# A graph layer's node loop: two candidate banks, ScalarE writes the candidate's biases into PSUM, and TensorE's stages in another order

### What is the reference?

```python
h = jnp.concatenate([x[row], x[col]], axis=-1)
msgs = jax.nn.silu(h @ W1.T + b1) @ W2.T + b2
agg = segment_sum(msgs, row) / (cnt + 1e-08)
gi = agg @ w_ih.T + b_ih
gh = x @ w_hh.T + b_hh
r = sigmoid(i_r + h_r); z = sigmoid(i_z + h_z)
n = tanh(i_n + r * h_n)                 # the candidate
x_new = (1.0 - z) * n + z * x
out = layernorm(x + gamma * (x_new - mu) / sqrt(var + 1e-05) + beta)
```

### What was edited?

`b_n` becomes two banks used in turn; the mean's transposes go into the bank of the sums (`b_mean = b_sum`). ScalarE gets a stage `put_n`, which copies a 512-wide tile of the candidate's constant biases into the tile's bank ahead of the products; the bias matmul of the hidden half is left out, and the products add to what the bank holds. The input half keeps its bias matmul, whose rows now hold only the part made from b2. TensorE's stages stand in another order, with the spread one tile ahead and behind the sums.

```diff
+        n_wide = sb("n_wide", [P, 2 * D], F32)
...
+                    for k, row in enumerate((b_ih, b_hh)):
+                        sp.dma_start(n_wide[:, k * D:(k + 1) * D], row[2 * D:3 * D].rearrange("(a n) -> a n", a=1).to_broadcast([P, D])).then_inc(rows_placed, 16)
...
-            b_pre, b_sum, b_mean, b_n = banks[2:6]
+            b_pre, b_sum, b_n = banks[2], banks[3], banks[4:6]
+            b_mean = b_sum
...
+                    for bank in banks[4:6]:
+                        nc.tensor.matmul(bank[:, :], ones2[:, :], whh[0][:, 0, 0:2 * D], start=True, stop=True)
...
                     def hidden_candidate(u, c):
                         pe.wait_ge(S["xl_done"], XS * u + (c + 1))
-                        if c >= 1:
-                            pe.wait_ge(S["cand_in_done"], XS * u + c)
-                        nc.tensor.matmul(b_n[:, D:2 * D], ones2[:, :], hn_bias[:, :], start=True, stop=False)
-                        split_product(b_n[:, D:2 * D], *x_parts(c), whh, 2 * D, 3 * D, False, True).then_inc(S["hn_done"], 1)
+                        pe.wait_ge(S["n_put"], XS * u + (c + 1))
+                        split_product(b_n[c % 2][:, D:2 * D], *x_parts(c), whh, 2 * D, 3 * D, False, True, True).then_inc(S["hn_done"], 1)
...
                         if c >= 1:
-                            pe.wait_ge(S["mean_ready"], XS * u + c)
+                            pe.wait_ge(S["ml_done"], XS * u + c)
...
-                        nc.tensor.matmul(b_n[:, 0:D], bias_rows, gi_bias[:, 2 * D:3 * D], start=True, stop=False)
-                        split_product(b_n[:, 0:D], *mean_parts(c), wc, 2 * D, 3 * D, False, True).then_inc(S["n_done"], 1)
+                        nc.tensor.matmul(b_n[c % 2][:, 0:D], bias_rows, gi_bias[:, 2 * D:3 * D], start=False, stop=False, skip_group_check=True)
+                        split_product(b_n[c % 2][:, 0:D], *mean_parts(c), wc, 2 * D, 3 * D, False, True, True).then_inc(S["n_done"], 1)
...
-                        run(pe, ((0, spread_sources), (-1, transpose_mean), (0, hidden_gates), (-1, input_gates), (0, sum_messages),
-                                 (2, transposes), (0, hidden_candidate)), -2, NT + 1)
+                        run(pe, ((-1, transpose_mean), (0, hidden_gates), (-1, input_gates), (0, sum_messages), (1, spread_sources),
+                                 (0, hidden_candidate), (2, transposes)), -2, NT + 1)
...
+                    def put_n(u, c):
+
+                        if c >= 2:
+                            act.wait_ge(S["cand_in_done"], XS * u + (c - 1))
+                        nc.scalar.activation(b_n[c % 2][:, :], n_wide[:, :], ACT.Copy).then_inc(S["n_put"], 1)
...
-                        run(act, ((-1, mean_high), (1, x_high), (1, copy_sel_t), (0, silu), (-5, second_norm), (2, widen_sel), (-1, gates), (-1, candidate), (0, scale_sum)), -2, NT + 5)
+                        run(act, ((-1, mean_high), (1, x_high), (1, copy_sel_t), (0, silu), (-5, second_norm), (2, widen_sel), (0, put_n), (-1, gates), (-1, candidate), (0, scale_sum)), -2, NT + 5)
```

More of the change, by code:

```diff
@@ L95, in build @@
         gi_bias = sb("gi_bias", [P, 3 * D], F32R)
-        hn_bias = sb("hn_bias", [P, D], F32R)
+        n_wide = sb("n_wide", [P, 2 * D], F32)
         ones2 = sb("ones2", [P, P], F32R)
@@ L204, in _ @@
                     sp.wait_ge(rows_low, 1)
[L205 to L208, removed]
+                    sp.dma_start(gi_bias[2:3, 0:2 * D].bitcast(F32), c_high[:, 0:2 * D].bitcast(F32)).then_inc(rows_placed, 16)
+                    sp.dma_start(gi_bias[3:4, 0:2 * D].bitcast(F32), c_low[:, 0:2 * D].bitcast(F32)).then_inc(rows_placed, 16)
+                    for k, row in enumerate((b_ih, b_hh)):
+                        sp.dma_start(n_wide[:, k * D:(k + 1) * D], row[2 * D:3 * D].rearrange("(a n) -> a n", a=1).to_broadcast([P, D])).then_inc(rows_placed, 16)
                 @block.gpsimd
@@ L261, in _ @@
                     nc.vector.memset(ones2[:, :].bitcast(F32), 1.0)
-                    nc.vector.memset(hn_bias[:, :].bitcast(F32), 0.0)
                     nc.vector.memset(gi_bias[:, :].bitcast(F32), 0.0).then_inc(bias_cleared, 1)
@@ L804, in _ @@
                         nc.vector.tensor_tensor(further_i[:, 1, :], more_f[:, 1, :], more_f[:, 0, :], ALU.subtract).then_inc(further_done, 1)
-            names = ("slot_ready sel16_ready sel_ready selt_copied xt_done xh_done xl_done "
+            names = ("n_put slot_ready sel16_ready sel_ready selt_copied xt_done xh_done xl_done "
                      "pre_done pre_ready sum_done inv_done mean_ready mt_done mh_done ml_done hn_done rz_done n_done "
@@ L919, in transposes, with split_product @@
                         last.then_inc(S["xt_done"], 1)
-                    def split_product(bank, high, low, weight, a, z, first, last):
+                    def split_product(bank, high, low, weight, a, z, first, last, put=False):
                         n = 0
@@ L926, in split_product @@
                             for k in range(KC):
-                                mm = nc.tensor.matmul(bank, left(k), right[:, k, a:z], start=first and n == 0, stop=last and n == 5)
+                                mm = nc.tensor.matmul(bank, left(k), right[:, k, a:z], start=first and n == 0, stop=last and n == 5,
+                                                      skip_group_check=put)
                                 n += 1
@@ L1075, in _ @@
                     with act.If(rounds["ACT"] <= FAST):
-                        run(act, ((-1, mean_high), (1, x_high), (1, copy_sel_t), (0, silu), (-5, second_norm), (2, widen_sel), (-1, gates), (-1, candidate), (0, scale_sum)), -2, NT + 5)
+                        run(act, ((-1, mean_high), (1, x_high), (1, copy_sel_t), (0, silu), (-5, second_norm), (2, widen_sel), (0, put_n), (-1, gates), (-1, candidate), (0, scale_sum)), -2, NT + 5)
                     with act.Else():
-                        in_turn(act, (widen_sel, x_high, copy_sel_t, silu, further, scale_sum, mean_high, gates, candidate,
+                        in_turn(act, (widen_sel, put_n, x_high, copy_sel_t, silu, further, scale_sum, mean_high, gates, candidate,
                                       second_norm), further)
@@ L1114, in reset_gate @@
                         dve.wait_ge(S["n_done"], XS * u + (c + 1))
-                        nc.vector.scalar_tensor_tensor(out=u_sb[:, c % 2, :], in0=trz[:, c % 2, 0:D], scalar=1.0, in1=b_n[:, D:2 * D],
+                        nc.vector.scalar_tensor_tensor(out=u_sb[:, c % 2, :], in0=trz[:, c % 2, 0:D], scalar=1.0, in1=b_n[c % 2][:, D:2 * D],
                                                        op0=ALU.add, op1=ALU.mult).then_inc(S["u_done"], 1)
@@ L1121, in candidate_input @@
                             dve.wait_ge(S["cand_done"], XS * u + (c - 1))
-                        nc.vector.scalar_tensor_tensor(out=cand_in[:, c % 2, :], in0=u_sb[:, c % 2, :], scalar=0.5, in1=b_n[:, 0:D],
+                        nc.vector.scalar_tensor_tensor(out=cand_in[:, c % 2, :], in0=u_sb[:, c % 2, :], scalar=0.5, in1=b_n[c % 2][:, 0:D],
                                                        op0=ALU.mult, op1=ALU.add).then_inc(S["cand_in_done"], 1)
```

### Where does the old version spend its time?

The page is one execution under the profiler, slowest core; times in us unless marked ns, Lnnn a source line. Parts: engine busy times, 40 slices in busy tenths (PEclk is TensorE's granted clock), DMA queues, the critical chain, the costliest instruction groups (busy, mean ns, idle before and its releaser), DMA issues.

```text
span 3637.8 us, 90994 instructions
## 1 busy us (share of the span) xinstructions
PE 3500.2 (96%) x23135; PEld 3064.6 (84%) x23136; DVE 3233.5 (89%) x10590; ACT 2216.4 (61%) x5591; POOL 2632.1 (72%) x3189
## 2 busy tenths in 40 slices
PE   6999999999899999999999999999999999999997
PEld 5888888888688888888888888888888888888886
DVE  6888888888699999999999999999999999999998
ACT  4666666665466666666666666666666666666665
POOL 3666666666577777777777777777777777777775
PEclk9999999999999999999999999999999999999999
DMA  5666666666333333333333333333333333333332
GB/s 173 237 241 237 237 237 242 232 236 229 105 118 115 112 112 115 117 114 112 114 117 115 112 112 114 117 113 113 112 116 116 114 112 115 116 115 112 114 116 79
DMA packets 271088, 517.45 MB, mean 142 GB/s; under 512 B 55366, under 2 KB 157542, under 8 KB 258632
## 3 DMA queue, kind: packets, MB, share of 16 engines
q1 hardware_dynamic: 214760, 414.12, 34.3%
q0 software_dynamic: 56288, 102.89, 9.2%
HBM read 311.18 MB, written 205.62 MB: 142 GB/s over the span
## 4 chain that ended last, share of the span: by engine, by line
DVE 32%; PE 29%; issue 10%; ACT 3%; DVEq 1%; DMA 0%; POOL 0%; SPq 0%; POOLq 0%
PE bank L927 15%; DVE sb_g_sb L1169 4%; DVE sb_u_sb L1115 4%; DVE sb_cand_in L1122 4%; PE bank L947 4%; DVE sb_stats L1139 4%; DVE sb_stats L1189 3%; DVE sb_xn L1134 3%; ACT sb_mh L1012 3%; PE bank L958 3%; PE bank L957 3%; PE bank L977 2%; DVE sb_pre L1099 2%; DVE sb_sel L1107 2%; DVE sb_shift L1208 2%
## 5 line engine op out<-in xcount | busy, mean ns | idle before, releaser
L1260 POOL DMA_INDIRECT sb_got<-xb_rows,sb_slot x782 | 771.2, 986 | 195.6 <-issue 192.6
L631 POOL DMA_INDIRECT edge_table<-sb_pay,sb_index x586 | 574.2, 980 | 196.3 <-issue 186.3
L927 PE MATMUL bank<-sb_whh,sb_xh 128*128 128x512 f32 (+1 forms) x3128 | 711.2, 349 | 0.0
L1273 POOL TENSOR_TENSOR sb_msg_l<-sb_msg,sb_msg_h 128x512 fp32r<-128x512 f32 x391 | 571.0, 1460 | 166.6 <-ACT sb_msg L1028 161.5
L927 PE MATMUL bank<-sb_wc,sb_mh 128*128 128x512 f32 (+1 forms) x3128 | 681.1, 339 | 0.0
L927 PEld LDWEIGHTS bank<-sb_wc,sb_mh 128*128 128x128 f32 x3128 | 507.4, 188 | 75.3
L927 PEld LDWEIGHTS bank<-sb_whh,sb_xh 128*128 128x128 f32 x3128 | 480.1, 189 | 36.1
L1012 ACT ACTIVATE sb_mh<-bank 128x384 fp32r<-128x384 f32 x391 | 192.6, 493 | 477.4 <-PE bank L977 477.4
L1053 ACT ACTIVATE sb_cand<-sb_cand_in 128x256 f32<-128x256 f32 x391 | 163.2, 417 | 477.5 <-DVE sb_cand_in L1122 477.5
L927 PE MATMUL bank<-sb_whh,sb_xl 128*128 128x512 f32 (+1 forms) x1564 | 401.3, 337 | 0.0
L927 PE MATMUL bank<-sb_wc,sb_ml 128*128 128x512 f32 (+1 forms) x1564 | 401.2, 337 | 0.0
(11 more groups left out here) (149 smaller groups left out, 9501.1 us busy)
## 6 DMA issues: line engine op xcount, KB each, us to landing
sb_part<-xa_rows SPq DMA_DIRECT2D x390, 256.0 KB, 3.2
xa_rows<-sb_parts SPq DMA_DIRECT2D x97, 1024.0 KB
sb_xs<-in_x_dram SPq DMA_DIRECT2D x390, 128.0 KB, 2.0
out_dram<-sb_out_sb SPq DMA_DIRECT2D x390, 128.0 KB, 1.8
sb_x<-in_x_dram SPq DMA_DIRECT2D x97, 512.0 KB
xb_rows<-sb_rows SPq DMA_DIRECT2D x97, 512.0 KB, 2.7
sb_got<-xb_rows,sb_slot POOLq DMA_INDIRECT x782, 3.5
edge_table<-sb_pay,sb_index POOLq DMA_INDIRECT x586
```

The source lines that it names most:

```text
L631: pool.indirect_dma_start(table, bass.IndirectOffsetOnAxis(ap=index[:, c % 2, n:n + 1], axis=0), pay[:, c % 2, n:n + 1], None, bounds_chec ...
L927: mm = nc.tensor.matmul(bank, left(k), right[:, k, a:z], start=first and n == 0, stop=last and n == 5)
L1260: pool.indirect_dma_start(got[:, c % 3, r * D:(r + 1) * D], None, xb_rows, bass.IndirectOffsetOnAxis(ap=slot[:, (c // GROUP) % 2, r, c % G ...
L1273: nc.gpsimd.tensor_tensor(msg_l[:, c % 2, :, :], msg[:, :, :], msg_h[:, c % 2, :, 0:D].bitcast(F32), ALU.subtract).then_inc(S["msg_l_done" ...
```

### How fast was the old version?

| | before |
|---|---|
| median of 3 runs | 3640.13 us |
| profiled execution, its own time | 3639.49 us |
| its span in the trace | 3637.8 us |
| PE busy | 3500.2 us (96%) |
| DVE busy | 3233.5 us (89%) |
| POOL busy | 2632.1 us (72%) |
| ACT busy | 2216.4 us (61%) |
| granted TensorE clock, mean | 0.996 |

### What did the forecast say?

The prediction took VectorE to bound the node loop. Winning 0.26 us a tile over 391 tiles, 102 us, gave about 3540 us, with a range of 3500 to 3600 and a 0.85 chance of faster.

### What happened to the run time?

The edit saved 4.2% of the run time.

The changed kernel takes 3488.02 us (median of three runs, 3487.51 to 3490.07) against 3640.13 us before: ratio 0.9582, 95% interval 0.9561 to 0.9604.

The account below looks back on a forecast made before the run.

Parts of the forecast that it names:

- this wait as the source: TensorE's hidden candidate bias matmul waits for the previous tile's candidate input, so the spread comes late; a second bank ends that.
- the spread's new place and the dropped bias matmul: On TensorE, the spread running right behind the sums and the bias matmul taken out help end VectorE's first wait.
- 0.26 us a tile: VectorE's idle time before the add of destinations, 96.4 us in 378 tiles, taken as the expected gain.
- 0.35 us as all there was to win: VectorE's idle time before the add of destinations and the mean's low part, 0.26 and 0.09 us a tile; most can go.
- The likeliest case, 3540 us: A gain of 0.26 us a tile in the node loop, 102 us over 391 tiles, giving about 3540 us.
- the second wait: VectorE's idle time before the mean's low part, mostly waiting for ScalarE's high part: 34.4 us, 0.09 us a tile.
- the upper bound of 0.35 us, 3505 us: Both VectorE waits in the node loop go entirely, 0.35 us a tile, giving about 3505 us.
- ScalarE's copy should just fit: The 512-column copy before the gates' tanh, 0.60 to 0.65 us, fits as ScalarE starts each tile some 0.4 us earlier.
- The way to a slower kernel: ScalarE starts no earlier; its copy exceeds 0.46 us of slack, delaying VectorE 0.14 us a tile: 3695 us; chance of slower 0.10.
- VectorE bounds the kernel: In the node loop from about 960 us on, VectorE is busy 6.33 of 6.88 us a tile and bounds the kernel.

### Why the direction was right and the size too small

**The main cause of the gain is the wait that the second bank took away.** Before, TensorE's hidden half of the candidate waited until VectorE had read the one candidate bank. Two things for which VectorE waited stood behind it on TensorE: the spread of the source rows, which VectorE's add of destinations needs, and the transposes of the mean, from which ScalarE makes the mean's high part and then VectorE its low part. With two banks and nothing else (old order, bias matmul kept) the kernel took 3512.32 us, 128 of the 152 us. The new order of TensorE's stages with the one bank took 3593.24 us, 47 us: VectorE's wait moved from the add of destinations (0 us left) to the mean's low part (106.8 us in 2400 us). On top of the banks, the put (ScalarE's copy of the biases in place of the bias matmul) gave 10 us in the old order, and the new order 14 us more. These small shares hold for that sequence alone: with two banks, the bias matmul and the new order the kernel took 3570.00 us, 58 us more than in the old order, with the long instructions told at the end of this part. The prediction named this wait as the source, and was right; it also gave the spread's new place and the dropped bias matmul a part, which turned out small once the wait was gone.

The Trainium skill (Perfetto Trace Analysis, Matmuls) advises to rotate independent groups of matmuls through PSUM banks, so that the reading of one overlaps the next; the run with two banks alone agrees: 3512.32 us against 3640.70.

**The step that failed is the size of the gain: the term "0.26 us a tile", with 0.35 us as all there was to win; it measured 0.40 us.** I had read the idle time before the add of destinations (96.4 us in 378 tiles, 0.26 us a tile) as the price of the wait. The residual is VectorE's instruction ahead of that add. From one start to the next, averaged over the timeline from 1500 to 2100 us, the two lie 1.192 us apart before and 0.835 us after, so the wait's removal brought 0.357 us. Some 0.257 us of that is the idle time; 0.077 us more comes because in these traces an instruction of VectorE that waits for nothing starts about 0.08 us before the profile's end of the one ahead (4985 of 7409 instructions after the change start 0.07 to 0.09 us before it), while one that waits starts after it; and the residual itself got 0.023 us shorter. The add and the mean's low part came 0.066 us closer (0.782 to 0.716 us). Less 0.02 us lost behind the candidate input (VectorE's read of the candidate bank), that is 0.40 us a tile, and 391 times 0.40 is 156 us, against 152 measured. The likeliest case, 3540 us, took none of the second wait, and neither it nor the upper bound of 0.35 us, 3505 us, counted the overlap.

**"ScalarE's copy should just fit" was right, and only just.** The put took 0.607 us, as its neighbours of that width did; the 0.15 us of idle time before ScalarE's tanh is now 0. The tanh's reader on VectorE has the same 0.06 us of idle time before it as before, but the tanh now ends 0.06 us ahead of it (the median) where it had ended 0.31 us ahead. The way to a slower kernel, a tanh that holds up VectorE, did not come about, since the mean's transposes and ScalarE's high part came earlier, as forecast: ScalarE's wait for them fell from 1.22 to 0.79 us a tile, and its high part starts 2.08 us behind VectorE's candidate input where it had started 2.50 us behind it, 0.4 us earlier.

**"VectorE bounds the kernel" was too simple once the wait was gone.** After the change both engines hold the loop: the chain of waits that ended last has 71% of the span on PE (29% before), while VectorE's idle time before the mean's low part still stands at 26.8 us of 2400. GpSimd copies a table of edge slots every third tile. With that copy moved behind GpSimd's low part of the messages, which took 73 of 93 us of TensorE's wait before the sums (two rows that may overlap) and all but 2.5 of the 25.8 us that VectorE waited for the mean's high part, the changed kernel fell to 3451.04 us, and there the put in place of the bias matmul was worth 41 us. The prediction gave the removed matmul no price of its own.

One thing remains open. With two banks, the bias matmul on TensorE and the new order, VectorE's new state (the instruction that writes x_new) ran about 1.7 us instead of 0.42 in 66 of 359 tiles, and this kernel took 3570.00 us. With GpSimd's slot copy moved these vanished (3491.90 us). Why the same kernel with the old order had none, though GpSimd's low part of the messages began 0.2 us behind the new state in 118 of its tiles too, no run shows.

### What carries over to other kernels?

When one engine waits late in a loop, look for the wait further up that made its supplier late: here, moving the supplier's stage forward moved most of the idle time to the next reader (47 us won), while a second buffer for the result that held the supplier up took it away (128 us). Price a wait on a busy engine by start-to-start times, since the idle time in the profile leaves out the overlap that unheld instructions have (0.08 us here). After such a change ask again which engine binds, because small work taken off the new one can then count nearly in full: here one matmul of 0.12 us brought 0.105 us a tile (41 us) in the new order with the slot copy out of the way, and 0.03 us a tile (10 us) in the old order with the copy in its old place.

### What did the hardware show that was not expected?

VectorE instructions with two SBUF inputs can be held until a GpSimd instruction ends. In the kernel before, the residual takes about 0.94 us in 384 of 391 tiles, where it starts 0.04 to 0.22 us behind GpSimd's difference, and always ends 0.28 us after that; in the other 7 tiles it takes 0.48 us. From the timeline of the kernel before, near its end, VectorE:

```profile
3619.22 0.96 DVE L1184 SCALAR_TENSOR_TENSOR sb_o_sb<-sb_g_sb,sb_rstd,sb_xbeta 128x256 f32<-128x256 f32 x1
...
3625.56 0.48 DVE L1184 SCALAR_TENSOR_TENSOR sb_o_sb<-sb_g_sb,sb_rstd,sb_xbeta 128x256 f32<-128x256 f32 x1
```

and GpSimd:

```profile
3619.17 0.74 POOL L1267 TENSOR_TENSOR sb_diff<-sb_xs,sb_cand 128x256 f32<-128x256 f32 x1 [0.25 <-ACT sb_cand L1053]
...
3625.84 0.79 POOL L1267 TENSOR_TENSOR sb_diff<-sb_xs,sb_cand 128x256 f32<-128x256 f32 x1 [1.20 <-ACT sb_cand L1053]
```

The first starts 0.05 us behind GpSimd's difference and ends 0.27 us after it; the second starts 0.28 us ahead of it and is not held. The long new states (1.7 us instead of 0.42, with the bias matmul kept on TensorE and the new order) ended 0.29 us after GpSimd's low part of the messages in the same way. The Trainium skill (SBUF — State Buffer, SBUF: two separate sides) says that VectorE, with two SBUF inputs, and GpSimd share a pair of ports as an exclusive lock, that the first to start has it for its whole instruction, and that the other blocks. The residual agrees with that. The long new states do not by the profile's starts, as they began 0.2 us before the GpSimd instruction that they outwaited, so the starts do not tell which of the two gets through in a near tie. GpSimd's own duration goes with the outcome: in that kernel the low part took 1.19 to 1.21 us in the 65 such tiles where the new state was long, 1.25 to 1.27 us in the 50 where it was not, and 1.40 to 1.49 us where the two began together and the new state ran its usual 0.42 us. So GpSimd seems to be held in turn.
